# Relative logits in the kernel's memory: stored head by head, with pads of a full tile, and read back by one transfer for each query tile

## The chip, the cores and the metric

The kernel runs on 8 cores of one Trainium2 chip. All cores run the same program, each on its own half of one batch element. The metric is device time in microseconds (us) of the slowest core, taken as the median of the runs. TensorE does the matrix products (PE, its weight loads PEld), VectorE (DVE), ScalarE (ACT) and GpSimd (POOL) the work on elements, SyncE (SP) issues the transfers. TensorE's clock has two levels, which the profile shows as a granted clock of 1.00 (2.4 GHz) and 0.50 (1.2 GHz).

## The reference

A block `x + 0.5 ffn(norm x)`, then `x + attention(norm x)`, then `x + 0.5 ffn(norm x)`, on x of shape (4, 512, 128). The FFN is a mixture of 8 experts of width 352 (two of them weighted in for each token) and a shared one of width 192. The attention has 16 heads of width 8 and learned relative positions that reach 99 tokens to each side:

```
q4 = q_pos.reshape(L, -1, H, HD)
logits = jnp.einsum('lbhd,hmd->lbhm', q4, used)          # m: 199 distances, zero rows beyond
logits = logits.at[:, :, :pad_len].add(-NEG)             # beyond the reach: + (-NEG), NEG = 1e8
logits = logits.at[:, :, -pad_len:].add(-NEG)
...                                                      # shifted so that row q starts at its own distance
pos = _rel_pos_logits(q_pos, rel_emb).reshape(b, H, n, n)
probs = jax.nn.softmax(logits + pos, axis=-1)
```

Through the reshapes of the reference, `q_pos` for the relative part comes from other tokens than q for the products with k; the kernel calls these tokens "afar". Keys beyond the reach get no weight, so each query tile needs only a window of keys.

## The kernel before

Each core owns 256 queries (two tiles of 128, `QT = 2`) and sees 356 keys (`NK`, with a halo of 100). The activations lie with features on the partitions during the FFN and with queries on the partitions in the attention. All engines walk one list, `STEPS`, written out by `all_steps`; each engine picks its kinds of step from it, so the order of the list is the order of each engine.

The list runs through these stages. Job 0 is the first FFN on the 356 tokens of "afar" and halo; job 1 the first FFN on the core's own 256 tokens; then norm, q, k and v of these (a serial chain), the 32 (tile, head) pairs of the attention in 8 groups of four, and job 2, the second FFN. An FFN job has `NU` = 24 rounds: in each, six products for the two up projections in split fp32 (L983, L984, L987), the activation (L825, ScalarE, into `th`), the product with it (L697, VectorE, into `g`), the expert's weight (L549, POOL) and the down product (L1020), some rounds behind.

The relative logits are made during job 1, once q of the "afar" tokens is there. In each of eight rounds two steps `piece` follow the round's own work: TensorE multiplies q of one tile with the 200 columns of two heads (L1071), and ScalarE copies the 2 x 199 results from PSUM into `rl` (L901). `rl` has a row for each query of the tile, laid out as (j, column, r), where head = 4 j + r: neighbouring elements belong to four different heads, and a copy writes every fourth element. On both sides of the 199 columns lie 16 and 15 pad columns, which POOL sets to -1e8 (`pad`, L556 and L557). When a j is complete (two pieces), SP writes its rows, 3,680 bytes for each query, to the scratch tensor `rel_rows` in memory, with a row step that is one column longer than a row (L500). Read back with a row step of exactly a row, the rows come out shifted by one column for each query. That shift is the skew the reference makes with its reshapes.

SP reads it back (L511) in groups of 16 queries: since the pads are only 16 wide, a group of 16 rows shares one window of 215 columns, and eight transfers for each tile put these windows into `band`, at the window's own place. What no transfer writes is -1e8 beforehand: POOL sets all of `band` in nine steps `clear` (L565). `band` shares its memory with the FFN's whole weights (`w1`, `w3`), which are dead once their low parts are made; eight of the nine sets wait for that. `s_sk` counts the landed reads, `s_rw` the landed writes, and a piece of the second tile waits for the write of the same j of the first.

In the heads, TensorE makes the products of q and k for a head (`dot`, L1092), and VectorE adds the head's part of the band to them, writes the scores and their maximum (`score`, L740); every second head is then shifted by its maximum on VectorE (L748), the others on POOL (L570). TensorE turns the scores (L1105), ScalarE takes the exponential (L908), and TensorE multiplies with v (L1127). The band operand of L740, `skew[qt][:, h // 4, :, h % 4]`, has a step of four elements. The first tile has 228 keys in its window, the second 328. Between the heads stand the steps of the first tile's way out (`oback`, `onorm` with the reciprocal L755, `oturn`, `oproj`, and the residual add L763).

Of the kernel before, what the change touches and what calls it, by code (L numbers as in the profile page):

```python
# [84 lines left out]
GROUP = 16  # L85
QL = GROUP
QP = QL + NREL + QL - 1
ROW = H * QP
QS = P * (ROW + 4)
QW = NREL + GROUP  # L90

# [10 lines left out]
CLEAR_PARTS = 8  # L102
CLEAR_AT = [(2 * WUP, BAND_AT[-1])] + [(2 * WUP * i // CLEAR_PARTS, 2 * WUP * (i + 1) // CLEAR_PARTS) for i in range(CLEAR_PARTS)]

# [113 lines left out]
def all_steps():  # L218
# [7 lines left out]
    def put(*at):  # L226
        for i, kind in at:
            rounds[i].append(kind)


    put((0, ("clear", 0)), (5, ("stat", 1, 0)), (6, ("stat", 1, 1)), (7, ("variance", 1)), (10, ("rsqrt", 1)), (11, ("scale", 1)),
        (12, ("flip", 1)), (12, ("flip_high", 1)), (13, ("flip_low", 1)), (13, ("whole", 1)),
        (16, ("relr", 0)), (18, ("relr", 1)), (20, ("relr", 2)), *[(21 + i, ("relr", 3 + i)) for i in range(4)],
        *[(13 + 2 * i, ("pick_of", i)) for i in range(NJ + 1)], (30, ("pad",)))
    spread_out([("clear", i + 1) for i in range(CLEAR_PARTS)], rounds, 20, 20 + 13)

# [76 lines left out]
def build_program(nc):  # L313
# [13 lines left out]
    with ExitStack() as ctx:  # L327
# [15 lines left out]
        skew = [band[:, BAND_AT[qt]:BAND_AT[qt + 1]].rearrange("p (j w r) -> p j w r", j=NJ, r=4) for qt in range(QT)]  # L343
# [32 lines left out]

        rl = sb("rl", [P, NJ, QP, 4])
        rel, rel_rest, rel_high, rel_split = (rl[:].rearrange("p j q r -> p (j q r)")[:, i * NJ * RW:(i + 1) * NJ * RW] for i in range(4))
# [86 lines left out]
        def piece_move(m):  # L465
            j, row = m % PAIRS // 2, 2 * (m % 2)
            return (rl[:, j, QL:QL + NREL, row:row + 2].rearrange("p w r -> p r w"),
                    bank[:, misc_bank("piece", m), 0:2 * RW].rearrange("p (r w) -> p r w", r=2)[:, :, 0:NREL])
# [10 lines left out]
        def _(sp):  # L479
# [15 lines left out]
            sp.wait_ge(s_pad, 2)  # L495
            for qt in range(QT):
                for j in range(NJ):
                    sp.wait_ge(s_rl, qt * PAIRS + 2 * j + 2)
                    dst = bass.AP(scratch.tensor, scratch.offset + qt * QS + j * 4 * QP, [[ROW + 4, P], [1, 4 * QP]])
                    sp.dma_start(dst, rl[:, j].rearrange("p q r -> p (q r)")).then_inc(s_rw[qt][j], 16)  # L500
            sp.wait_ge(s_neg, len(CLEAR_AT))
            for qt in range(QT):
                for written in s_rw[qt]:
                    sp.wait_ge(written, 16)
                for a in range(P // GROUP):
                    c0 = max(GROUP * a, WIN_AT[qt])
                    width = GROUP * a + QW - c0
                    src = bass.AP(scratch.tensor, scratch.offset + qt * QS + GROUP * a * (ROW + 4) + 4 * (QL - 1 + c0 - GROUP * a),
                                  [[ROW, GROUP], [4 * QP, NJ], [1, 4 * width]])
                    dst = skew[qt][GROUP * a:GROUP * (a + 1), :, c0 - WIN_AT[qt]:c0 - WIN_AT[qt] + width, :]  # L510
                    sp.dma_start(dst.rearrange("p j w r -> p j (w r)"), src).then_inc(s_sk[qt], 16)  # L511
# [6 lines left out]
        def _(pool):  # L518
# [7 lines left out]

            nc.gpsimd.memset(v[:], 1.0).then_inc(s_ones, 1)
# [24 lines left out]
            def pad():  # L552


                pool.wait_ge(s_relr, 7)
# [3 lines left out]
            def clear(i):  # L559

                if i == 1:

                    for done in s_wlo:
                        pool.wait_ge(done, len(PARTS))
                nc.gpsimd.memset(band[:, CLEAR_AT[i][0]:CLEAR_AT[i][1]], NEG).then_inc(s_neg, 1)  # L565

# [6 lines left out]
            for kind, *i in STEPS:  # L573
                if kind == "rsqrt":
                    rsqrt(*i)
                    if i[0] == 3:

                        pool.wait_ge(s_wide, 16)
                        pool.wait_ge(s_add, len(JOBS[0]) + len(JOBS[1]))
                        nc.gpsimd.tensor_tensor(xb[:], x[:, 0:QT, :], bp.unsqueeze(1).broadcast_to([P, QT, D]),  # L580
                                                ALU.add).then_inc(s_xb, 1)
                        fill(1)
                if kind == "low_part":
                    low_weights(*i)
                if kind == "weigh":
                    weigh(*i)
                if kind == "pad":
                    pad()
                    pool.wait_ge(s_pick_of, NJ)
                    fill(0)  # L590
                if kind == "clear":
                    clear(*i)
                if kind == "low" and i[0] % 2:
                    low(*i)

        @block.vector
        def _(dve):
# [133 lines left out]
            def score(n):  # L731
                qt, h = divmod(n, H)
                k0, count = KEYS[qt]
                if h == 0:
                    dve.wait_ge(s_sk[qt], 16 * (P // GROUP))
                    dve.wait_ge(s_fill, FILLS)
                if n >= min(SC_RING):
# [3 lines left out]
                                               skew[qt][:, h // 4, :, h % 4], 1.0, -3e38, ALU.add, ALU.max,  # L741
# [49 lines left out]
        def _(act):  # L791
# [103 lines left out]
            def piece(m):  # L895
# [3 lines left out]
                act.wait_ge(s_pad, 2)  # L899
# [316 lines left out]
```

## Time and profile before

| what | value |
|---|---|
| median of 3 runs | 191.99 us (191.76 to 192.21) |
| the profiled execution | 192.32 us, span of its slowest core (core 1) 190.5 us |
| spans of the eight cores | 185.7 to 190.5 us |
| busy share of the span, core 1 | PE 87%, PEld 72%, DVE 51%, ACT 50%, POOL 45% |
| the chain that ended last | PE 68%, DVE 8%, issue 8%, ACT 5%, DMA 4%, POOL 2% |
| of it, the copies into `rl` (L901) | 2% |
| of it, the scores (L740) | 1% and 1% |
| `th` (L825), 72 of them | 418 ns each |
| writes to `rel_rows` | 8 of 460 KB, 2.9 us to landing |
| reads from it | 16 of 115 to 215 KB; the 9 of 215 KB take 13.5 us to landing |

The page's section on busy time gives shares of the whole span; the stages differ, so a stretch has to be read by itself. The chain is followed back from the last instruction: what stands in it is what the end waited for. The profile is one execution of the eight-core program, and rows are of core 1, the slowest, where nothing else is said. A time to landing counts from the issue, so transfers queued behind others show long ones.

### The profile page before, as it was taken

What the parts mean: (1) busy time and instruction counts of PE and PEld (TensorE: products, weight loads), DVE (VectorE), ACT (ScalarE), POOL (GpSimd) and SP (SyncE); (2) the same over time, 40 slices, a digit from 0 to 9 for tenths busy, and PEclk for the clock granted to TensorE, in tenths of its full rate; (3) what the DMA queues carried; (4) which work ended last, traced back from release to release, by engine and by line L of the source; (5) the groups of instructions that cost most, each with busy time, mean ns of one, the idle gap of its engine ahead of it and who ended that gap; (6) DMA issues with size and microseconds to landing.
All of it is one profiled execution on the core that took longest, in us unless ns stands there. A gap on an engine that the chain in (4) does not pass through costs nothing.

```text
span 190.5 us, 3337 instructions; the slowest of 8 cores (185.7 to 190.5 us)
## 1 busy us (share of the span) xinstructions
PE 165.6 (87%) x1090; PEld 136.7 (72%) x1090; DVE 96.5 (51%) x279; ACT 94.6 (50%) x221; POOL 85.8 (45%) x117
## 2 busy tenths in 40 slices
PE   0395999999999999999996869999649789999992
PEld 0293988888888799877985735556426579999981
DVE  1428544746998384122315596797481139223331
ACT  3246257577844355999722424345235315464430
POOL 3283387747899765434413022132130010766560
PEclk9999589999999999999999995557996999999998
DMA  5999940000000000065699999000000000000000
GB/s 103 249 298 327 325 156 3 0 3 0 0 5 0 0 0 3 16 281 230 265 143 133 130 131 129 5 0 3 0 0 3 0 2 0 5 0 0 3 2 28
DMA packets 7009, 14.20 MB, mean 75 GB/s; under 512 B 976, under 2 KB 3856, under 8 KB 6864
## 3 DMA queue, kind: packets, MB, share of 16 engines
q1 hardware_dynamic: 6704, 13.88, 30.0%
q8 instruction: 9, 0.15, 0.4%
q10 hardware_dynamic: 288, 0.11, 0.2%
q14 instruction: 8, 0.07, 0.2%
HBM read 10.09 MB, written 3.90 MB: 73 GB/s over the span
## 4 chain that ended last, share of the span: by engine, by line
PE 68%; DVE 8%; issue 8%; ACT 5%; DMA 4%; SPq 3%; POOL 2%; DVEq 0%; ACTq 0%; POOLq 0%
PE bank L1020 16%; PE bank L983 10%; PE bank L987 9%; PE bank L984 9%; PE bank L1105 7%; DMA band<-w_in 4%; PE bank L1002 4%; PE bank L1127 3%; PE bank L1092 2%; ACT rl L901 2%; DVE weight L740 1%; PE bank L1071 1%; PE bank L1054 1%; DVE sc L740 1%; PE bank L948 1%
## 5 line engine op out<-in xcount | busy, mean ns | idle before, releaser
L549 POOL TENSOR_TENSOR g<-g,weight 128x256 f32<-128x256 f32 (+1 forms) x66 | 53.7, 832 | 42.8 <-DVE g L697 17.6
L983 PE MATMUL bank<-xhi,w_hi 128*128 128x256 f32 (+1 forms) x144 | 56.4, 392 | 3.3 <-DVE g L697 2.3
L697 DVE TENSOR_TENSOR g<-th,bank 128x256 f32<-128x256 f32 (+1 forms) x66 | 29.5, 452 | 45.2 <-ACT th L825 42.7
L825 ACT ACTIVATE th<-bank 128x256 f32<-128x256 f32 (+1 forms) x72 | 29.8, 418 | 39.4 <-PE bank L987 37.8
L1020 PE MATMUL bank<-g,w 128*128 128x256 f32 (+1 forms) x144 | 47.5, 415 | 0.1
L987 PE MATMUL bank<-xlo,w_hi 128*128 128x256 f32 (+1 forms) x144 | 44.2, 307 | 0.0
L984 PE MATMUL bank<-xhi,w_lo 128*128 128x256 f32 (+1 forms) x144 | 44.1, 306 | 0.0
L983 PEld LDWEIGHTS bank<-xhi,w_hi 128*128 128x128 f32 x144 | 28.3, 197 | 8.3 <-DVE g L697 2.8
L984 PEld LDWEIGHTS bank<-xhi,w_lo 128*128 128x128 f32 x144 | 28.3, 197 | 3.3 <-issue 0.4
L987 PEld LDWEIGHTS bank<-xlo,w_hi 128*128 128x128 f32 x144 | 28.0, 194 | 0.1
L1020 PEld LDWEIGHTS bank<-g,w 128*128 128x128 f32 x144 | 22.7, 191 | 1.6 <-POOL g L549 0.8
L908 ACT ACTIVATE g<-bank 128x256 f32<-128x256 f32 (+1 forms) x32 | 13.4, 437 | 18.0 <-PE bank L1105 17.1
L536 POOL TENSOR_TENSOR rstd<-ve,mhalf 128x3 f32<-128x3 f32 (+2 forms) x6 | 4.2, 708 | 22.4 <-DVE ve L614 22.4
L740 DVE CUSTOM_DVE_ANT_0 weight<-bank,band 128x328 f32<-128x328 f32 x16 | 11.3, 747 | 5.5 <-PE bank L1092 5.5
L901 ACT COPY rl<-bank 128x398 f32<-128x398 f32 x16 | 12.8, 915 | 0.1
L570 POOL TENSOR_SCALAR weight<-weight,smax 128x328 f32<-128x328 f32 x8 | 4.9, 613 | 14.7 <-DVE smax L740 14.7
L960 PE MATMUL bank<-ident,xn 128*128 128x128 f32 x7 | 1.9, 351 | 10.7 <-DVE xn L623 10.6
L1127 PE MATMUL bank<-g,v 128*32 128x128 f32 (+1 forms) x160 | 11.0, 359 | 0.0
L1002 PE MATMUL bank<-ident,spread 128*128 128x128 f32 x56 | 10.7, 288 | 0.0
L948 PE MATMUL bank<-ident 128*128 128x128 f32 x77 | 10.6, 274 | 0.0
L570 POOL TENSOR_SCALAR sc<-sc,smax 128x228 f32<-128x228 f32 x8 | 3.8, 475 | 14.9 <-DVE smax L740 14.9
L799 ACT CAST w_hi<-band 128x384 fp32r<-128x384 f32 (+3 forms) x16 | 7.7, 507 | 4.7 <-DMA band<-w_in 4.6
(104 smaller groups left out, 226.3 us busy)
## 6 DMA issues: line engine op xcount, KB each, us to landing
rel_rows<-rl SPq DMA_DIRECT2D x8, 460.0 KB, 2.9
band<-rel_rows SPq DMA_DIRECT2D x9, 215.0 KB, 13.5
band<-w_in SPq DMA_DIRECT2D x10, 192.0 KB, 6.9
sc<-pick_in SPq DMA_DIRECT2D x1, 1024.0 KB, 11.7
w<-w_in SPq DMA_DIRECT2D x2, 384.0 KB, 8.2
band<-w_in SPq DMA_DIRECT2D x2, 256.0 KB, 7.7
w<-w_in SPq DMA_DIRECT2D x1, 512.0 KB, 9.7
band<-w_in SPq DMA_DIRECT2D x2, 224.0 KB, 8.8
```

Source lines behind the costliest of these rows:

```text
L549: nc.gpsimd.tensor_tensor(gc[0:m, at, 0:w], g[0:m, n % G_RING, 0:w], weight[0:m, UNITS[u][0][0], 0:w], ALU.mult).then_inc(s_gc, 1)
L697: nc.vector.tensor_tensor(to, th[0:m, n % TH_RING, 0:w], h3, ALU.mult).then_inc(s_g, 1)
L740: nc.vector.tensor_tensor_reduce(scored(n), bank[:, DOT_BANK + n % ROWS_OF_HEADS, 0:count], skew[qt][:, h // 4, :, h % 4], 1.0, -3e38, ALU ...
L825: nc.scalar.activation(th[0:m, n % TH_RING, 0:w], bank[0:m, b1, c1:c1 + w], ACT.Silu).then_inc(s_th, 1)
L901: nc.scalar.copy(*piece_move(m)).then_inc(s_rl, 1)
L908: nc.scalar.activation(pT[:, n % PT_RING, 0:w], bank[:, TURN_BANK + n % 2, 0:w], ACT.Exp, scale=-1.0).then_inc(s_pT, 1)
L983: mm(out, hi_w[:, cols], hi_x, start=True, stop=False)
L984: mm(out, lo_w[:, cols], hi_x, start=False, stop=False)
L987: ins = mm(out, hi_w[:, cols], lo_x, start=False, stop=True)
L1002: ins = nc.tensor.transpose(bank[:, b, i * P:(i + 1) * P], comb[:, i, e:e + 1].broadcast_to([P, P]), ident[:])
L1020: mm(bank[:, Y_BANK, 0:w], w2[0:m, u, :], hidden, start=(u == 0), stop=(u == NU - 1)).then_inc(s_y, 1)
L1127: ins = mm(bank[VW * row:VW * (row + 1), O_BANK[part], j * P:(j + 1) * P], v[0:m, kt, n % H, :], pT[0:m, n % PT_RING, kt * P:(kt + 1) * P] ...
```

## The change

The scratch row of a query now holds head after head, each with 128 pad columns, 199 logits and 128 pad columns. `rl` holds the 199 columns of each head without pads. The pads in memory are written by four transfers (two sides of two tiles) from a piece of `band` that POOL sets to -1e8 at its very start; SP issues them behind the loads. Each j is written as four runs for each query. The band of a tile is then read by a single transfer over 128 partitions and 16 heads, of the window's whole width, so that `band` needs no set. The reads wait for the pads (`s_pad`), for the low parts of all weights (`s_wlo`, until now POOL's wait) and for the writes. The band operand of L740 becomes unbroken. The step `pad` becomes `fill`, which stays with POOL and comes six rounds sooner; it sets only the unused columns of the scores' buffer. The pieces of ScalarE no longer wait for the pads.

```diff
-GROUP = 16
-QL = GROUP
-QP = QL + NREL + QL - 1
+PAD = P
+QP = PAD + NREL + PAD
 ROW = H * QP
-QS = P * (ROW + 4)
-QW = NREL + GROUP
+QS = P * (ROW + 1)
...
-    put((0, ("clear", 0)), (5, ("stat", 1, 0)), ...
+    put((5, ("stat", 1, 0)), ...
-        *[(13 + 2 * i, ("pick_of", i)) for i in range(NJ + 1)], (30, ("pad",)))
-    spread_out([("clear", i + 1) for i in range(CLEAR_PARTS)], rounds, 20, 20 + 13)
+        *[(13 + 2 * i, ("pick_of", i)) for i in range(NJ + 1)], (24, ("fill", 0)))
...
-        skew = [band[:, BAND_AT[qt]:BAND_AT[qt + 1]].rearrange("p (j w r) -> p j w r", j=NJ, r=4) for qt in range(QT)]
+        skew = [band[:, BAND_AT[qt]:BAND_AT[qt + 1]].rearrange("p (h w) -> p h w", h=H) for qt in range(QT)]
...
-        rl = sb("rl", [P, NJ, QP, 4])
+        rl_flat = sb("rl", [P, 4 * NJ * RW]); rl = rl_flat[:, 0:H * NREL].rearrange("p (h w) -> p h w", h=H)
...
-            return (rl[:, j, QL:QL + NREL, row:row + 2].rearrange("p w r -> p r w"),
+            return (rl[:, 4 * j + row:4 * j + row + 2, :],
...
-            sp.wait_ge(s_pad, 2)
+            sp.wait_ge(s_neg, 1)
+            for qt in range(QT):
+                for c0 in (0, PAD + NREL):
+                    dst = bass.AP(scratch.tensor, scratch.offset + qt * QS + c0, [[ROW + 1, P], [QP, H], [1, PAD]])
+                    sp.dma_start(dst, band[:, 2 * WUP:2 * WUP + H * PAD].rearrange("p (h w) -> p h w", h=H)).then_inc(s_pad, 16)
             for qt in range(QT):
                 for j in range(NJ):
                     sp.wait_ge(s_rl, qt * PAIRS + 2 * j + 2)
-                    dst = bass.AP(scratch.tensor, scratch.offset + qt * QS + j * 4 * QP, [[ROW + 4, P], [1, 4 * QP]])
-                    sp.dma_start(dst, rl[:, j].rearrange("p q r -> p (q r)")).then_inc(s_rw[qt][j], 16)
-            sp.wait_ge(s_neg, len(CLEAR_AT))
+                    dst = bass.AP(scratch.tensor, scratch.offset + qt * QS + 4 * j * QP + PAD, [[ROW + 1, P], [QP, 4], [1, NREL]])
+                    sp.dma_start(dst, rl[:, 4 * j:4 * j + 4, :]).then_inc(s_rw[qt][j], 16)
+            for done in s_wlo:
+                sp.wait_ge(done, len(PARTS))
+            sp.wait_ge(s_pad, 16 * 2 * QT)
             for qt in range(QT):
                 for written in s_rw[qt]:
                     sp.wait_ge(written, 16)
-                for a in range(P // GROUP):
-                    ...
-                    sp.dma_start(dst.rearrange("p j w r -> p j (w r)"), src).then_inc(s_sk[qt], 16)
+                src = bass.AP(scratch.tensor, scratch.offset + qt * QS + PAD - 1 + WIN_AT[qt], [[ROW, P], [QP, H], [1, KEYS[qt][1]]])
+                sp.dma_start(skew[qt], src).then_inc(s_sk[qt], 16)
...
+            nc.gpsimd.memset(band[:, 2 * WUP:2 * WUP + H * PAD], NEG).then_inc(s_neg, 1)
             nc.gpsimd.memset(v[:], 1.0).then_inc(s_ones, 1)
...
-                nc.gpsimd.memset(rl[:, :, 0:QL, :], NEG).then_inc(s_pad, 1)
-                nc.gpsimd.memset(rl[:, :, QL + NREL:QP, :], NEG).then_inc(s_pad, 1)
...
-                nc.gpsimd.memset(band[:, CLEAR_AT[i][0]:CLEAR_AT[i][1]], NEG).then_inc(s_neg, 1)
...
-                    dve.wait_ge(s_sk[qt], 16 * (P // GROUP))
+                    dve.wait_ge(s_sk[qt], 16)
...
-                                               skew[qt][:, h // 4, :, h % 4], 1.0, -3e38, ALU.add, ALU.max,
+                                               skew[qt][:, h, :], 1.0, -3e38, ALU.add, ALU.max,
...
-                act.wait_ge(s_pad, 2)
```

## Rows read from the trace of the kernel before

**Rows 1.** The cores: span and mean granted clock, of the slowest and the quickest

```profile
core 1: 190.5 us, clock 0.924
core 3: 185.7 us, clock 0.966
```

**Rows 2.** The page's 40 slices of 4.76 us: granted clock, busy tenths of the transfers

```profile
PEclk9999589999999999999999995557996999999998
DMA  5999940000000000065699999000000000000000
```

**Rows 3.** Busy us (count) of PE, PEld, DVE, ACT, POOL; clock; DMA; cores 1, 3

```profile
60.00:77.00 17.00, 17.00 (x118) 15.21 (x117) 9.10 (x27) 8.35 (x24) 11.34 (x18) 1.00 0.00 1
77.00:94.00 17.00, 16.49 (x106) 14.16 (x106) 4.11 (x11) 16.41 (x31) 7.23 (x10) 1.00 0.49 195
118.00:124.00 6.00, 6.00 (x48) 3.36 (x48) 3.54 (x13) 2.28 (x7) 0.95 (x2) 0.50 0.18 25
...
118.00:124.00 6.00, 5.75 (x58) 3.25 (x50) 5.94 (x21) 2.50 (x9) 2.19 (x4) 1.00 0.00 1
```

**Rows 4.** Groups by shape, core 1: busy us, mean ns of one, idle before

```profile
L901 ACT COPY rl<-bank 128x398 f32<-128x398 f32 x16 | 12.8, 915 | 0.1
L845 ACT COPY weight<-bank 128x256 f32<-128x256 f32 x16 | 5.9, 367 | 0.0
L893 ACT CAST q<-bank 128x512 fp32r<-128x512 f32 x2 | 1.2, 587 | 1.4 <-PE bank L1055 1.4
L740 DVE CUSTOM_DVE_ANT_0 sc<-bank,band 128x228 f32<-128x228 f32 x16 | 8.3, 559 | 2.0 <-PE bank L1092 1.9
L740 DVE CUSTOM_DVE_ANT_0 weight<-bank,band 128x328 f32<-128x328 f32 x16 | 11.3, 747 | 5.5 <-PE bank L1092 5.5
L697 DVE TENSOR_TENSOR g<-th,bank 128x256 f32<-128x256 f32 x44 | 18.2, 419 | 32.6 <-ACT th L825 32.5
L697 DVE TENSOR_TENSOR g<-th,bank 128x356 f32<-128x356 f32 x22 | 11.3, 519 | 12.5 <-ACT th L825 10.2 <-POOL g L549 2.3
L1071 PEld LDWEIGHTS bank<-relr,q_afar 128*128 128x128 f32 x16 | 3.0, 188 | 2.2 <-ACT rl L901 1.9
```

**Rows 5.** Timeline of TensorE, core 1: start us, us; first and last piece rounds

```profile
77.42 0.71 PE L1071 MATMUL bank<-relr,q_afar 128*128 128x400 f32 x2
78.92 0.74 PE L1071 MATMUL bank<-relr,q_afar 128*128 128x400 f32 x2
...
91.58 0.40 PE L1054 MATMUL bank<-hi,pick_of 128*128 128x100 f32 x1
```

**Rows 6.** Timeline of VectorE in the heads, core 1

```profile
109.93 0.55 DVE L740 CUSTOM_DVE_ANT_0 sc<-bank,band 128x228 f32<-128x228 f32 x1 [0.28 <-PE bank L1092]
...
122.98 0.74 DVE L740 CUSTOM_DVE_ANT_0 weight<-bank,band 128x328 f32<-128x328 f32 x1 [1.35 <-PE bank L1092]
...
131.37 0.75 DVE L740 CUSTOM_DVE_ANT_0 weight<-bank,band 128x328 f32<-128x328 f32 x1 [1.22 <-PE bank L1092]
...
134.63 0.26 DVE L755 RECIPROCAL orec<-bank 128x16 f32<-128x16 f32 x1
```

**Rows 7.** Transfers of rel_rows, core 1: writes and reads; two reads in 97.8:98.9

```profile
L500 SPq DMA_DIRECT2D rel_rows<-rl x8: 319/320/331, 80.0 to 93.3; - x8
...
L511 SPq DMA_DIRECT2D band<-rel_rows x2: 578/582/587, 97.6 to 98.2; - x2
DMA to landing us min/median/max: 8.3/8.8/9.3
```

**Rows 8.** Packets of core 1, from 6 to 14 and from 93 to 120 us

```profile
DMA packets 1552, 2.18 MB, mean 272 GB/s; under 512 B 159, under 2 KB 1353, under 8 KB 1552
...
DMA packets 1445, 3.68 MB, mean 136 GB/s; under 512 B 281, under 2 KB 345, under 8 KB 1443
```

**Rows 9.** Timeline of POOL at the start, core 1

```profile
0.76 1.38 POOL L527 MEMSET v<- 128x1536 f32 x1
5.25 0.87 POOL L536 TENSOR_TENSOR rstd<-ve,mhalf 128x3 f32<-128x3 f32 x1 [3.12 <-DVE ve L614]
```

More of the change, by code:

```diff
@@ L100 @@
 FILLS = sum((k0 > 0) + (k0 + count < KEY_TILES[qt] * P) for qt, (k0, count) in enumerate(KEYS))
-CLEAR_PARTS = 8
-CLEAR_AT = [(2 * WUP, BAND_AT[-1])] + [(2 * WUP * i // CLEAR_PARTS, 2 * WUP * (i + 1) // CLEAR_PARTS) for i in range(CLEAR_PARTS)]
 VW = 32
@@ L228, in put @@
             rounds[i].append(kind)
-    put((0, ("clear", 0)), (5, ("stat", 1, 0)), (6, ("stat", 1, 1)), (7, ("variance", 1)), (10, ("rsqrt", 1)), (11, ("scale", 1)),
+    put((5, ("stat", 1, 0)), (6, ("stat", 1, 1)), (7, ("variance", 1)), (10, ("rsqrt", 1)), (11, ("scale", 1)),
         (12, ("flip", 1)), (12, ("flip_high", 1)), (13, ("flip_low", 1)), (13, ("whole", 1)),
         (16, ("relr", 0)), (18, ("relr", 1)), (20, ("relr", 2)), *[(21 + i, ("relr", 3 + i)) for i in range(4)],
-        *[(13 + 2 * i, ("pick_of", i)) for i in range(NJ + 1)], (30, ("pad",)))
-    spread_out([("clear", i + 1) for i in range(CLEAR_PARTS)], rounds, 20, 20 + 13)
+        *[(13 + 2 * i, ("pick_of", i)) for i in range(NJ + 1)], (24, ("fill", 0)))
     end = NU + DOWN_LAG
@@ L375, in build_program @@
         v = sb("v", [P, 3, H, VW])
-        rl = sb("rl", [P, NJ, QP, 4])
-        rel, rel_rest, rel_high, rel_split = (rl[:].rearrange("p j q r -> p (j q r)")[:, i * NJ * RW:(i + 1) * NJ * RW] for i in range(4))
+        rl_flat = sb("rl", [P, 4 * NJ * RW]); rl = rl_flat[:, 0:H * NREL].rearrange("p (h w) -> p h w", h=H)
+        rel, rel_rest, rel_high, rel_split = (rl_flat[:, i * NJ * RW:(i + 1) * NJ * RW] for i in range(4))
         sc = [sb("sc0", [P, SC_RING[0], KEY_TILES[0] * P]),
@@ L550, in weigh @@
                                         ALU.mult).then_inc(s_gc, 1)
-            def pad():
-                pool.wait_ge(s_relr, 7)
-                nc.gpsimd.memset(rl[:, :, 0:QL, :], NEG).then_inc(s_pad, 1)
-                nc.gpsimd.memset(rl[:, :, QL + NREL:QP, :], NEG).then_inc(s_pad, 1)
[L559 to L564, printed above, removed]
-                nc.gpsimd.memset(band[:, CLEAR_AT[i][0]:CLEAR_AT[i][1]], NEG).then_inc(s_neg, 1)
             def low(n):
@@ L586, in _ @@
                     weigh(*i)
-                if kind == "pad":
-                    pad()
+                if kind == "fill" and i[0] == 0:
                     pool.wait_ge(s_pick_of, NJ)
                     fill(0)
-                if kind == "clear":
-                    clear(*i)
                 if kind == "low" and i[0] % 2:
```

5 lines of the change are left out of this document (removed).

## The prediction

> **What bounds the kernel now.** I read the profile in this order. First the cores, because the time is that of the slowest: core 1 takes 190.5 us at a mean granted clock of 0.924, core 3 takes 185.7 us at 0.966 [rows 1]. Then the page's slices: on core 1 the clock is low in four of them, 114 to 133 us, and the transfers stand still from about 28 to 76 us [rows 2]. Then the busy time by stretch. The FFN of job 1 is TensorE's: 17.00 us busy of 17 from 60 to 77 us. From 77 to 94 us the relative logits are woven in, and ScalarE is busy for 16.41 of 17 us; TensorE falls just short of full. From 94 us a serial chain (drain, norm, q and k) runs until the heads begin. In the heads two regimes show. At clock 0.50 TensorE has 6.00 us of 6 and VectorE 3.54; on core 3, at clock 1.00 in the same stretch, VectorE has 5.94 of 6 and TensorE no longer sets the pace [rows 3]. After the heads TensorE has it again, and nothing of the change lies there.
>
> **The copies of the logits (L901).** They write every fourth element of `rl`; after the change they write two runs of 199. One now takes 915 ns for 398 elements. Copies of ScalarE into unbroken rows take 367 ns for 256 and 587 for 512 [rows 4], that is 0.86 ns an element, so 398 should take 367 + 142 x 0.86 = 489 ns. That is 16 x 0.42 = 6.8 us off ScalarE. What of it lies on the path is read from TensorE. Each of eight rounds holds two piece products. The first round, which waits for no copy, takes 78.92 - 77.42 = 1.50 us; all eight and the halo projection (two short products, which I put at 0.24 us) take 91.58 - 77.42 = 14.16 us. At 1.50 us each they would take 12.24, so **1.9 us** are ScalarE's [rows 5]. The waits say the same from the other side: the weight loads of the pieces were idle for 2.2 us, 1.9 of it for L901 [rows 4]. Bounds: 0 (the copy is no shorter) and 2.2 (all of that idle time). After it a round is TensorE's: ScalarE would have 2 x 0.49 us and one `th` of about 0.4, against 1.50.
>
> **The scores (L740).** Their second operand now has a step of four elements and becomes unbroken. They take 559 ns for 228 columns and 747 for 328, 1.88 ns a column, where a product of VectorE with one operand in PSUM and unbroken rows takes 419 ns for 256 and 519 for 356, 1.00 ns a column [rows 4]. No row shows L740 on unbroken rows: it may be slow by itself, saving 0, or run at 1.00 ns, saving 0.88 x 228 = 0.20 us and 0.88 x 328 = 0.29 us. I take the second: the ScalarE copy with the same step costs about 1.9 ns an element too ((915 - 150) / 398, where 150 is the fixed part of 367 - 256 x 0.86), so the step and not the operation is what both share.
>
> The Trainium skill (SBUF — State Buffer, Door 1: The DMA port swizzle) says that accesses to the same 16-byte line of SBUF run at full rate and each crossing to a new line pays. Four fp32 elements are such a line, so by the page each element of `rl` and of the band crosses one; by it the saving would be the full one, without it the scores' part could be nothing.
>
> On the path: at the start of the heads VectorE leads, its first four scores go one after another from 109.93 us and the first transposes wait for them: 4 x 0.20 = **0.8 us**. Between 114 and about 131 us the clock is low and TensorE is full, so shorter scores give nothing there. After it, at clock 0.93 to 1.00, two groups of four scores stand in the chain: the one from 131.37 until the reciprocal at 134.63 [rows 6], and the next, which the residual add waits for. Each would give 4 x 0.29 = 1.2 us. I count one, **1.2 us**, since a lead of 2.7 us won earlier puts the other before the point at which the clock comes back. Bounds: 0 and 0.8 + 2.4 = 3.2 (with the second group at the start shortened too, 4.0).
>
> **The transfers.** Each write of a group becomes 512 pieces of 796 bytes, 32 for each of 16 engines, where it was 128 of 3,680. Two reads take the place of 16: 2,048 pieces of 912 bytes (1.87 MB), 2,048 of 1,312 (2.69 MB), together 4.56 MB where it was 3.15. Now 16 reads are issued over 10 us, each to only 16 partitions; the eighth is issued at 98.2 and lands 9.3 us later, at 107.5, which is 2.4 before the first score [rows 6, 7]. In that stretch the engines are busy throughout with 2.5 KB pieces and move 136 GB/s, while the weight loads, to all 128 partitions and in 1.4 KB pieces, move 272 GB/s in a stretch just as full [rows 8]. So the old reads are limited by something other than the size of their pieces, and I take the spread over partitions. At 272 GB/s the new reads take 6.9 and 9.9 us. The last write is issued at 93.3 now [rows 7], and would be at 91.0 (1.9 earlier, and 0.4 for the last copy). Read 0 then lands near 101, read 1, which waits for the last write, near 111. They are needed at about 108.0 and 120 (109.93 - 1.9, and 122.98 - 1.9 - 0.8), so they are **hidden**. All else in SP's queue, the output, comes 70 us later.
>
> The upper bound of a piece: the 1,552 packets of the loads in 8 us are 97 for each engine, 82 ns each if the cost went by the piece and not by the byte [rows 8].
>
> The Trainium skill (DMA: Bandwidth & Descriptors, How a descriptor splits into AXI transactions) speaks against the change: a piece that does not start on a 256-byte boundary fetches from the boundary below. By it I estimate, for 912 bytes at starts 4 bytes apart, up to 8 beats on top of 29, which makes read 0 about 8.8 us instead of 6.9; still hidden.
>
> **The pads** move from POOL's sets of the row ends of `rl` and the nine sets of the band to four transfers of 2,048 pieces of 512 bytes (4.2 MB). SP issues them behind the last weight load at about 15 us, and they run when the weights are in, near 28 us. At 272 GB/s they take 15 us, at 82 ns a piece 512 x 0.082 = 42 us, done by 70; the next transfer is issued near 79 [rows 2, 7]. Cost **0**, by the cover of that idle stretch. POOL loses its sets, nine of the band and two of `rl`; POOL was not what TensorE waited for from 28 to 77 us, where TensorE is full, so this is 0. The new set of 2,048 columns stands at POOL's start: 1,536 columns take 1.38 us, so about 1.8 us; the set of `v` then ends near 4.0, and the first `rstd` starts at 5.25 after a wait of 3.12 [rows 9]. Nothing is late. At the other end, if it were put behind 1.2 us more, the first norm would be late by that.
>
> **Sum.** 1.9 + 0.8 + 1.2 = 3.9 us off the profiled execution's 192.32 us (span 190.5 and 1.8 around it) is 188.4; the median of the runs is 0.33 lower, so **188.1 us**.
>
> **Rivals.**
> (a) The forecast, 188.1, by its bounds 186.0 to 189.6. Chance 0.50.
> (b) L740 is slow by itself. Only the copies gain: 192.0 - 1.9 = 190.1. For it: no row has that operation unbroken. Against it: the equal price of the step on ScalarE. 0.12.
> (c) The other side: the reads keep their old rate, because it comes from reading short runs at odd addresses of memory and not from the 16 partitions. At 136 GB/s read 0 takes 13.7 us and lands near 107, just in time; read 1 takes 19.8 more and lands near 127, where the second tile's scores want it at 120. That is 6 to 7 us late: 194.5. It decides from the point at which 4.56 MB don't pass between 93.4 and 120 us, a rate of 171 GB/s; the profile's own reads are below it, its weight loads above. 0.11.
> (d) The cost goes by the piece: at 82 ns, eight writes of 32 pieces take 21 us, from 79 to about 100, the first read 10.5 more with its start, near 112, 4 us late; 192.1. Against it: the pieces of the weight loads carry 1.4 KB in those 82 ns, so bytes explain them as well. 0.06.
> (e) The clock. Core 3 shows 1.00 where core 1 shows 0.50, and is 4.8 us shorter [rows 1, 3]. The low stretch sets in after the thin stretch from 94 to 112 us; with TensorE fed sooner it could be shorter on all eight cores, and VectorE's lead would then count in full: 185.0. 0.11. Or it comes as often and cuts into more work, one to four us more than the forecast, around 191: 0.10. One core of eight in the long stretch is enough for this.
>
> The time is that of (a). What a measurement can tell from no change is about 0.2%, 0.4 us. The range 185.4 to 192.3 leaves out (c) and the ends of (e), together a little under 0.2. Faster: (a), (b) but 0.01, (e) short, half of (e) long, half of (d): 0.50 + 0.11 + 0.11 + 0.05 + 0.03 = 0.80. Slower: (c), half of (d) and part of (e) long: 0.11 + 0.03 + 0.02 = 0.16. Same: 0.04.
>
> **What would show it.** L901 near 0.49 us and ScalarE under 12 us of the 17 from 77 to 94; eight rounds in about 12.3 us. L740 near 0.36 and 0.46 us. Read 0 landing 8 to 10 us after its issue; no idle time of L740 put down to a transfer. Pads done before 70 us. The first score near 108 us. The forecast is wrong if L740 stays at 559 ns, if VectorE's first score waits for a transfer, or if the low clock lasts on the slowest core for much more or less than now, four slices of 4.8 us.

## The result, and the profile after

The changed kernel takes 204.89 us (median of 4, 202.15 to 206.08), the kernel before 192.1 beside it: ratio 1.055, 95% interval 1.044 to 1.066. It is slower by 5.5%; the forecast was 188.1 us in 185.4 to 192.3. Medians here are over all executions of a kernel, while ratios and their intervals leave out disturbed ones (one die long at a lower clock, or over 1.5% above the fastest) where a kernel has others, so that the two need not agree; the profiled execution of the changed kernel, with a span of 203.9 us at a mean clock of 0.905, is such a one.

First the page's slices, on core 6, the slowest (one slice is 5.1 us), and the chain; the first two lines answer to [rows 2]:

```profile
PEclk9999999999999999955695899855799699999998
DMA  4999999999999999994698999300000000000000
GB/s 104 213 328 308 326 195 75 79 77 71 76 74 75 81 67 111 106 98 43 146 79 98 197 301 299 114 0 0 3 0 0 3 2 0 3 2 0 3 0 26
...
PE 60%; DMA 16%; DVE 7%; issue 6%; SPq 4%; ACT 4%; POOL 1%; POOLq 0%; DVEq 0%; ACTq 0%
PE bank L998 14%; DMA rel_rows<-rl 12%; PE bank L961 9%; PE bank L965 8%; PE bank L962 8%; PE bank L1083 6%; DMA band<-w_in 4%; PE bank L980 3%; PE bank L1105 3%; PE bank L1070 2%; SPq L499 1%; SPq L481 1%; PE bank L1032 1%; PE bank L926 1%
```

The stretch in which the transfers stood still, 28 to 76 us, is now full, and at only 75 GB/s. Before, DMA was 4% of the chain; now it is 16%, and 12 of these are one thing, the writes of the logits. Then the stretches (busy us and count of PE, PEld, DVE, ACT and POOL; then clock, DMA share, GB/s), which answer to [rows 3]:

```profile
60.00:77.00 17.00, 17.00 (x120) 15.54 (x119) 8.76 (x26) 10.36 (x28) 8.12 (x12) 1.00 1.14 75
77.00:94.00 17.00, 5.52 (x37) 4.96 (x35) 1.27 (x3) 3.66 (x9) 3.41 (x5) 0.79 1.04 100
94.00:106.00 12.00, 8.98 (x42) 7.30 (x42) 1.59 (x4) 4.25 (x11) 2.16 (x3) 0.73 0.64 93
118.00:124.00 6.00, 4.12 (x30) 3.31 (x28) 2.60 (x10) 1.94 (x5) 1.79 (x4) 1.00 1.01 286
```

Until 77 us nothing is lost: TensorE is busy for 17.00 of 17 us while the pads are written. Between 77 and 94 us it is busy for 5.52 of 17. From 118 to 124 us the second read moves 286 GB/s. The groups by shape say who waited, and answer to [rows 4]:

```profile
L719 DVE CUSTOM_DVE_ANT_0 weight<-bank,band 128x328 f32<-128x328 f32 x16 | 7.3, 496 | 7.0 <-PE bank L1070 7.0
L1049 PE MATMUL bank<-relr,q_afar 128*128 128x400 f32 x16 | 7.3, 516 | 14.0 <-ACT rl L879 13.9
L879 ACT COPY rl<-bank 128x398 f32<-128x398 f32 x16 | 7.1, 495 | 22.6 <-DMA rel_rows<-rl 22.2 <-PE bank L1049 0.3
L719 DVE CUSTOM_DVE_ANT_0 sc<-bank,band 128x228 f32<-128x228 f32 x16 | 5.7, 391 | 2.8 <-PE bank L1070 2.8
```

The copies are at 495 ns (L901 was 915) and the scores at 391 and 496 (L740 was 559 and 747). But the copies were kept 22.2 us by the writes, and the products behind them 13.9. The chain and ScalarE's timeline give the place, and the transfers of `rel_rows` (L494 the pads, L499 the logits, L507 the reads) the cause; they answer to [rows 7]. The first line gives start, length and what stood in the chain:

```profile
82.88 24.84 DMA rel_rows<-rl
```

```profile
79.87 0.50 ACT L879 COPY rl<-bank 128x398 f32<-128x398 f32 x1
...
95.10 0.89 ACT L879 COPY rl<-bank 128x398 f32<-128x398 f32 x2 [13.85 <-DMA rel_rows<-rl]
```

```profile
L499 SPq DMA_DIRECT2D rel_rows<-rl x8: 359/360/3442, 76.1 to 108.7; - x8
L494 SPq DMA_DIRECT2D rel_rows<-band x4: 497/14402/16929, 15.5 to 44.9; - x4
L507 SPq DMA_DIRECT2D band<-rel_rows x2: 518/552/587, 109.3 to 117.4; - x2
```

A j is complete every 1.50 us. The first tile's four are written from 76.1 us on, and the second tile's first copy, which overwrites the first j of `rl`, waits until that write has landed, at 95.0. In 77 to 94 us the writes move 100 GB/s; four of them are 1.63 MB, 16.3 us. SP issues its last write at 108.7 us instead of 93.3, the reads at 109.3 and 117.4, and the first score starts at 127.75 us where it was 109.93 [rows 6]. So 17.8 us were lost before the heads, and 4.4 of them come back behind (the span grew by 13.4). The cores differ: ScalarE's wait for the writes is between 11.3 and 22.5 us on the eight, 18.0 in the mean, and core 6 is one of the three with the longest.

### The profile page after: what moved, and what is told of

The parts are those of the page before. It is cut to its first block, busy times and chain, and to the rows that moved or that the text cites. A ratio compares the mean times of both kernels' runs of the same rounds, so it can differ in the third digit from the quotient of the medians.

```text
span 203.9 us, 3308 instructions; the slowest of 8 cores (191.8 to 203.9 us)
## 1 busy us (share of the span) xinstructions
PE 166.3 (82%) x1090; PEld 138.3 (68%) x1090; DVE 87.5 (43%) x279; ACT 90.2 (44%) x221; POOL 78.7 (39%) x107
## 4 chain that ended last, share of the span: by engine, by line
PE 60%; DMA 16%; DVE 7%; issue 6%; SPq 4%; ACT 4%; POOL 1%; POOLq 0%; DVEq 0%; ACTq 0%
PE bank L998 14%; DMA rel_rows<-rl 12%; PE bank L961 9%; PE bank L965 8%; PE bank L962 8%; PE bank L1083 6%; DMA band<-w_in 4%; PE bank L980 3%; PE bank L1105 3%; PE bank L1070 2%; SPq L499 1%; SPq L481 1%; PE bank L1032 1%; PE bank L926 1%; DVE xn L602 1%
## 5 line engine op out<-in xcount | busy, mean ns | idle before, releaser
L546 POOL TENSOR_TENSOR g<-g,weight 128x256 f32<-128x256 f32 (+1 forms) x66 | 53.0, 819 | 64.5 <-DVE g L676 25.7
L998 PE MATMUL bank<-g,w 128*128 128x256 f32 (+1 forms) x144 | 48.7, 425 | 0.1
L998 PEld LDWEIGHTS bank<-g,w 128*128 128x128 f32 x144 | 23.4, 197 | 1.6 <-POOL g L546 0.8
L886 ACT ACTIVATE g<-bank 128x256 f32<-128x256 f32 (+1 forms) x32 | 13.2, 437 | 16.0 <-PE bank L1083 15.4
L1049 PE MATMUL bank<-relr,q_afar 128*128 128x400 f32 x16 | 7.3, 516 | 14.0 <-ACT rl L879 13.9
L879 ACT COPY rl<-bank 128x398 f32<-128x398 f32 x16 | 7.1, 495 | 22.6 <-DMA rel_rows<-rl 22.2
L1049 PEld LDWEIGHTS bank<-relr,q_afar 128*128 128x128 f32 x16 | 3.5, 217 | 15.9 <-ACT rl L879 15.4
L528 POOL TENSOR_TENSOR w_lo<-band,w_hi 128x384 fp32r<-128x384 f32 (+3 forms) x8 | 8.5, 1069 | 5.8 <-ACT w_hi L778 5.8
L719 DVE CUSTOM_DVE_ANT_0 weight<-bank,band 128x328 f32<-128x328 f32 x16 | 7.3, 496 | 7.0 <-PE bank L1070 7.0
L926 PEld LDWEIGHTS bank<-ident 128*128 128x128 f32 x77 | 9.2, 145 | 1.4 <-issue 0.9
L980 PE MATMUL bank<-ident,spread 128*128 128x128 f32 x56 | 10.0, 272 | 0.0
## 6 DMA issues: line engine op xcount, KB each, us to landing
rel_rows<-rl SPq DMA_DIRECT2D x8, 398.0 KB, 17.2
band<-rel_rows SPq DMA_DIRECT2D x1, 2624.0 KB, 13.2
band<-rel_rows SPq DMA_DIRECT2D x1, 1824.0 KB, 13.1
```

Of the source, the lines that this page charges most:

```text
L546: nc.gpsimd.tensor_tensor(gc[0:m, at, 0:w], g[0:m, n % G_RING, 0:w], weight[0:m, UNITS[u][0][0], 0:w], ALU.mult).then_inc(s_gc, 1)
L886: nc.scalar.activation(pT[:, n % PT_RING, 0:w], bank[:, TURN_BANK + n % 2, 0:w], ACT.Exp, scale=-1.0).then_inc(s_pT, 1)
L926: nc.tensor.transpose(bank[:, b, 0:P], ident[:], ident[:])
L980: ins = nc.tensor.transpose(bank[:, b, i * P:(i + 1) * P], comb[:, i, e:e + 1].broadcast_to([P, P]), ident[:])
L998: mm(bank[:, Y_BANK, 0:w], w2[0:m, u, :], hidden, start=(u == 0), stop=(u == NU - 1)).then_inc(s_y, 1)
```

## The experiments

All ratios are against the kernel before, run on the same chips; its median lay between 191.4 and 192.4 us.

**1. The layout alone.** The kernel before, with `rl`, scratch and band laid out head by head; the narrow pads inside the rows, its 3,680-byte writes and its 16 reads to 16 partitions stay.

```diff
-QS = P * (ROW + 4)
+QS = P * (ROW + 1)
...
-        rl = sb("rl", [P, NJ, QP, 4])
+        rl = sb("rl", [P, H, QP])
...
-                    dst = ... [[ROW + 4, P], [1, 4 * QP]])
+                    dst = ... [[ROW + 1, P], [1, 4 * QP]])
```

> The kernel before with the head-by-head layout alone: rl and band by head, pads of 16 columns inside rl, rows written in runs of 3,680 bytes, eight reads for each tile to 16 partitions as before, but each in 256 runs of 860 bytes where it was 64 of 3,440. No pads in memory, no short writes. If the whole loss of the change is the short writes and the copies and scores gain as measured (L879 495 ns, L719 391 and 496 ns in the changed kernel), it takes 188 to 189.5 us. Rival: the reads to 16 partitions get slower with their shorter runs (now 136 GB/s); then the first score waits for a transfer, and the time is 190 us or more.

Measured: 187.55 us, ratio 0.978 (0.967 to 0.989). The gain that the forecast worked out for the layout, -2%, is real. Two things in its trace are new. The reads, now at odd addresses but still to 16 partitions, move 143 GB/s from 92 to 112 us, as before [rows 8], where the one read over 128 partitions moved 286. And the writes move 260 GB/s; their single packets of 3,680 bytes take 238 ns in the median (188 to 242 over the eight cores) where they took 144 on every core:

```profile
DMA packets 940, 3.12 MB, mean 260 GB/s; under 512 B 96, under 2 KB 96, under 8 KB 938
```

Their size is the same. The row step was a multiple of 16 bytes and is now 4 bytes off one, and the writes follow each other every 1.5 us where it was 1.9. The scores waited 3.0 us for the reads behind them.

**2. Pads in long runs.** In the changed kernel, each tile is first filled with -1e8 in three runs of 9.7 KB a query; the logits' writes stay as they are.

```diff
-                for c0 in (0, PAD + NREL):
-                    dst = ... [[ROW + 1, P], [QP, H], [1, PAD]])
+                dst = ... [[ROW + 1, P], [2427, 3], [1, 2427]])
```

> The changed kernel with the pads written as whole rows of the scratch tensor: 128 rows x 3 runs of 9.7 KB for each tile, 7.5 MB in 768 pieces instead of 4.2 MB in 8,192, at the same addresses, whose rows start 4 bytes apart. The writes of the logits stay 796-byte pieces and wait for the pads. Theory 'short writes': the pads pass at about 270 GB/s, in under 30 us, done by 60 us, though they are 1.8 times the bytes; the logits' writes alone stay slow, 3 to 4 us each where a round pair gives 1.6, so the pieces of the second tile still wait some us: 194 to 199 us. Theory 'bytes written to memory': the pads take 1.8 times the 60 us of now and the time is over 220 us. Theory 'odd addresses of any length': the pads stay at 75 GB/s, 100 us, again over 220 us.

Measured: 198.65 us, ratio 1.032 (1.021 to 1.044). The pads now move at 239 GB/s and are done by about 57 us, far ahead of the first write at 81.1. The copies wait all the same:

```profile
L878 ACT COPY rl<-bank 128x398 f32<-128x398 f32 x16 | 7.1, 494 | 14.3 <-DMA rel_rows<-rl 13.9
```

So on the slowest cores 13.9 of the 22.2 us belong to the writes of the logits by themselves; the pads, still under way when these begin, account for the rest. Over the eight cores it is 2.2 to 13.9 us, 8.4 in the mean, of 18.0: about half.

**3. The pads alone.** The four pad transfers of the change added to the kernel before, into a tensor of their own.

```diff
+            for qt in range(QT):
+                for c0 in (0, 327):
+                    dst = bass.AP(other.tensor, ... + c0, [[16 * 455 + 1, P], [455, H], [1, P]])
+                    sp.dma_start(dst, band[:, 2 * WUP:2 * WUP + H * P]...)
```

> The kernel before, unchanged, with the changed kernel's four pad transfers added: 8,192 pieces of 512 bytes at rows 4 bytes apart, into a tensor of their own that nothing reads. It shows what the pads cost alone. Theory 'short unaligned writes': 75 GB/s, from 28 to about 88 us; the writes of the logits, issued from 80 us, queue behind them, the second tile's pieces wait for the first landing until about 90 us, and the rest goes at its old rate: 195 to 200 us. If the queue let later transfers pass, or the pads only suffered from neighbours that share lines with logits, it is 192.

Measured: 191.87 us, ratio 1.001 (0.996 to 1.005). From 30 to 72 us they move 85 GB/s:

```profile
GB/s 97 263 292 311 321 276 87 89 83 89 80 88 87 94 76 27 43 275 228 251 147 135 128 133 125 1 0 3 0 0 3 0 2 0 5 0 0 3 2 28
DMA packets 6941, 3.58 MB, mean 85 GB/s; under 512 B 57, under 2 KB 6936, under 8 KB 6936
```

They end in the slice of 71 to 76 us and the first write is issued at 79.5, so they cost nothing, with only a few us to spare. The 195 to 200 us expected did not come, since the pads were done by 76 us and not by 88. Logits next to the pads in memory are not what makes them slow either: here there are none, and they move 85 GB/s.

**4. Aligned runs.** In the changed kernel each head gets 208 columns instead of 199 and the row step becomes a multiple of 64 bytes, so that every run written starts and ends on a 64-byte boundary (832 bytes for the logits). The read's row step is still one column less, so the skew is kept. GpSimd sets the nine spare columns once.

```diff
-QP = PAD + NREL + PAD
-ROW = H * QP
+CORE = 208
+QP = PAD + CORE + PAD
+ROW = H * QP + 16 - 1
...
+                    pool.wait_ge(s_relr, 7)
+                    nc.gpsimd.memset(rl[:, :, NREL:CORE], NEG).then_inc(s_neg, 1)
```

> The changed kernel with every run of the scratch tensor, pads and logits, starting and ending on a 64-byte boundary: logits written 208 columns wide (9 of them -1e8), row step a multiple of 64 bytes. The same number of pieces, 512 and 832 bytes. Theory 'broken lines' (a piece that covers part of a 64-byte line costs a read and a write of it): pads at 250 GB/s or more, done before 50 us, writes landing in 3 to 4 us, time 187.5 to 189.5 us. Theory 'price by the piece' (a write costs some 110 ns however it lies): pads until about 88 us as now, time 202 to 205 us. Larger lines (256 or 512 bytes) would leave it in between.

Measured: 187.38 us, ratio 0.973 (0.964 to 0.981). No engine waits for a transfer of `rel_rows`. But the set stands in round 24, ahead of what it waits for, and GpSimd stood for it:

```profile
POOL rl L572 <- DVE relr L763: 6.1, 1, 6.1
```

**5. The same with the set in round 30.**

> The third experiment again, but POOL sets the 9 edge columns of rl at round 30, where the kernel before set its pads, and not at round 24, where POOL stood 6.1 us behind VectorE's making of relr and the first write was issued about 3 us later than with the layout alone (80.3 against 77.4 us). If that stand cost time on the path it takes 1 to 3 us less than the third experiment: 184.5 to 186.5 us. If TensorE was covered by work made ahead, the same 187.4.

Measured: 186.8 us, ratio 0.957 (0.948 to 0.965), the profiled execution 182.34 us. Median and ratio lie far apart, since the ratio rests on two of the six executions (182.34 and 183.33) and three took 186.7 to 187.4; the size of its gain rests on little, its rates don't. Its lines, against those of the changed kernel above:

```profile
PEclk9999699999999999999999997599997999999998
DMA  3999999992000000058879990000000000000000
```

```profile
L500 SPq DMA_DIRECT2D rel_rows<-rl x8: 359/360/360, 77.5 to 88.3; - x8
L495 SPq DMA_DIRECT2D rel_rows<-band x4: 536/3779/11467, 15.9 to 31.6; - x4
L508 SPq DMA_DIRECT2D band<-rel_rows x2: 359/896/1432, 88.9 to 93.4; - x2
```

The pads from 30 to 40 us, and the stretch that answers to TensorE's loss:

```profile
DMA packets 5349, 2.73 MB, mean 273 GB/s; under 512 B 42, under 2 KB 5348, under 8 KB 5348
```

```profile
77.00:94.00 17.00, 17.00 (x118) 16.15 (x117) 5.28 (x14) 11.75 (x30) 8.45 (x12) 1.00 0.74 221
```

The same number of pieces, the pads' as long as before and the logits' a little longer: the pads at 273 GB/s instead of 76; a write lands 3.0 us after its issue instead of 17.2; TensorE is full from 77 to 94 us.

**6. Pads inside the rows of SBUF.** Each j is written as one run for each query, of 5,232 bytes at odd addresses and with the sets in round 24, then of 5,376 bytes on 64-byte boundaries with the sets in round 30 (the last j has 512 bytes more). Neighbouring heads share their pads, and no pad is written in advance.

```diff
-                    dst = ... [[ROW + 1, P], [QP, 4], [1, NREL]])
-                    sp.dma_start(dst, rl[:, 4 * j:4 * j + 4, :]).then_inc(s_rw[qt][j], 16)
+                    w = JW if j == NJ - 1 else 4 * QP
+                    dst = ... [[ROW + 1, P], [1, w]])
+                    sp.dma_start(dst, rows[j][:, 0:w]).then_inc(s_rw[qt][j], 16)
```

> Pads of 128 columns kept, but between neighbouring heads shared and set inside the SBUF rows, so that each write of the logits carries them in one run of 5.2 KB for each query (5.4 MB in all, 1,024 pieces), and no pad transfer is left; one read for each tile as in the changed kernel. Theory 'short writes': writes at about 400 GB/s, 1.7 us of transfer each, reads at 270 to 300 GB/s, all hidden: 187.5 to 189.5 us, a version faster than both. Theory 'odd addresses of any length': each write at 75 GB/s takes 9 us, and the time is over 220 us.

> The fourth experiment with every run on 64-byte boundaries (5,376-byte runs, row step a multiple of 64 bytes) and with POOL's sets of rl at round 30 instead of 24. Theory 'broken lines': a long run breaks only two lines of some 80, so alignment gives little to its rate beyond what the fourth experiment had (about 270 GB/s with stretches at 400), at most a return to the 400 to 430 GB/s of the kernel before; transfers hidden, and 184.5 to 187.5 us once POOL no longer stands at round 24. If the fourth experiment's loss was in the transfers and not at POOL, it stays near 192.

Measured: odd, 192.95 us, ratio 1.000 (0.993 to 1.007), with 4.0 us of the copies' time lost to the writes and 5.9 of GpSimd's to the set; aligned, 183.41 us, ratio 0.959 (0.953 to 0.966), with five of six executions between 182.3 and 184.2. The writes from 85 to 100 us of the first and 78 to 90 us of the second:

```profile
DMA packets 740, 3.53 MB, mean 235 GB/s; under 512 B 78, under 2 KB 78, under 8 KB 739
```

```profile
DMA packets 795, 3.91 MB, mean 326 GB/s; under 512 B 80, under 2 KB 80, under 8 KB 794
```

The two kernels differ in two things, so the 4% between them is not the addresses' alone. The odd one lies above the 187.5 to 189.5 us that were expected of it, the aligned one below its 184.5 to 187.5. Packets of the first took 280 ns in the median in the stretch shown, those of the second, though longer, 218.

**7. Which boundary.** Experiment 5 with other steps: 200 columns a head (32 bytes), 204 (16 bytes), 202 (8 bytes). The diff is against experiment 5.

```diff
-CORE = 208
+CORE = 200
-ROW = H * QP + 16 - 1
+ROW = H * QP + 8 - 1
```

> The fifth kernel with runs on 32-byte boundaries instead of 64: logits 200 columns wide, 456 columns for a head, row step a multiple of 32 bytes, so that of the heads every other one starts in the middle of a 64-byte line. The same number of pieces. If memory takes lines of 32 bytes without a penalty, it takes the same time as the fifth. If the line is 64 bytes, half of the runs break two lines each: pads at about 110 to 130 GB/s, done near 65 to 70 us, writes of the logits at 130 to 150 GB/s, 2.7 to 3.2 us each where a group gives 3: 187 to 191 us.

> The kernel of the change with every run in memory on a 16-byte boundary (204 columns for each head, row step of 29,456 bytes; rows stay one column apart by the read's row step), runs of 512 and 816 bytes. Theory (what the writes need is a start on a boundary wider than 4 bytes; the 3,680-byte writes of the kernel before start on 16-byte boundaries and moved over 400 GB/s): pads at about 265 GB/s, done by about 42 us, packets of 512 bytes near 29 ns; logits writes above 300 GB/s; about 185.5 us, ratio 0.976 as with 32-byte boundaries. Rival (short runs need 32 bytes): 512-byte packets near 100 ns, the pads over 50 us long at 75 to 85 GB/s, the logits writes near 100 GB/s with waits of ScalarE on them, 198 to 205 us.

> The same with runs on 8-byte boundaries (202 columns for each head, row step of 29,320 bytes), runs of 512 and 808 bytes. Theory (any boundary of 16 bytes or more is enough, 8 is not): 512-byte packets near 100 ns, pads at 75 to 90 GB/s until about 75 us, logits writes near 100 GB/s, 200 to 205 us. Rival (only the 4-byte starts are slow): packets of 512 bytes near 29 ns, pads done by about 42 us, 185 to 187 us. A price in between (50 to 60 ns) would say that the cost follows the share of starts off a wider boundary.

Measured: 185.54 us, ratio 0.976 (0.968 to 0.985), for 32 bytes; 188.1, 0.979 (0.968 to 0.989), for 16; 192.74, 1.005 (0.999 to 1.011), for 8. The first two ratios are weak, and nothing below rests on them. Neither side of the last two expectations held: the rate goes down in steps. The pads while they run alone, in order 32, 16 and 8 bytes (10, 20 and 32 us of each), and the changed kernel's (46 us):

```profile
DMA packets 5178, 2.63 MB, mean 263 GB/s; under 512 B 35, under 2 KB 5178, under 8 KB 5178
```

```profile
DMA packets 4764, 2.44 MB, mean 122 GB/s; under 512 B 38, under 2 KB 4761, under 8 KB 4761
```

```profile
DMA packets 5577, 2.87 MB, mean 90 GB/s; under 512 B 48, under 2 KB 5573, under 8 KB 5573
```

```profile
DMA packets 6763, 3.48 MB, mean 76 GB/s; under 512 B 52, under 2 KB 6759, under 8 KB 6759
```

Sixteen engines share these packets, so one 512-byte piece takes 16 x 10 / 5178 us = 31 ns in the mean, and 67, 92 and 109 ns. The 92 takes in the last us, in which the pads run out; from 36 to 60 us it is 4,503 packets at 96 GB/s, 85 ns. Now count the 32-byte units that a piece fills only in part. On 32-byte boundaries there are none. On 16-byte boundaries half of the pieces start in the middle of a unit and have two, one in the mean; on 8 bytes three quarters have two, 1.5; on 4 bytes seven eighths, 1.75. The extra time is 36 / 1.0, 54 / 1.5 and 78 / 1.75 ns: 36, 36 and 45 ns for each unit filled in part. These are means over a long stretch, not the time of each piece: in the changed kernel half of the 796-byte packets of core 6 took 38 ns or less, as aligned ones do, and others up to 2.1 us.

**8. An end off the boundary.** If that is the rule, a piece that starts on a boundary and ends off it pays for one unit. The right pads are made 136 columns wide and the 199 logits written over their first columns; all runs start on 32 bytes, and the logits' 796 bytes end inside a unit. The second kernel also puts the sources in SBUF on such boundaries.

```diff
-                for c0 in (0, PAD + NREL):
+                for c0, w in ((0, PAD), (QP - RPAD, RPAD)):
...
+            sp.wait_ge(s_pad, 16 * 2 * QT)
```

> As the kernel with 32-byte boundaries, but the right pads are 136 columns wide (544 bytes) and the 199 logits are written over their first columns, so no set of GpSimd and no wait of ScalarE is added. Every run starts on a 32-byte boundary; the logits' runs are 796 bytes and end in the middle of a 32-byte unit, and in SBUF their sources start at multiples of 796 bytes. Theory A (only where a run starts counts): pads done by about 43 us, 796-byte packets near 38 ns as with 800, logits writes above 300 GB/s, no wait of ScalarE on them, about 185 us, ratio 0.975. Theory B (each unit written in part costs, at the end as at the start): pads as fast, but all 2,048 runs of a tile have one such end; at some 70 ns for each beside the 38, the logits writes go at about 115 GB/s, and it takes 190 to 196 us. Rival C (a source in SBUF at an odd address costs): the same as B here, and it goes away in the next kernel.

> The same, with the 199 columns of each head in SBUF at a step of 200, so that the sources start on 32-byte boundaries too; the runs written are still 796 bytes. Theory A: as before it, about 185 us. Theory B: the 796-byte packets stay near 110 ns in the mean, 190 to 196 us. Rival C: packets near 38 ns, writes above 300 GB/s, about 185 us.

Measured: 187.75 us, ratio 0.982 (0.973 to 0.991), and 188.17, 0.982 (0.975 to 0.990). The pads are fast. Packets of 796 bytes take 97 and 90 ns in the mean on the slowest cores (68 to 97 and 68 to 94 over the eight), packets of 800 bytes 39 to 40 in experiment 7. A packet's own time overlaps with others'. By the count of experiment 7, with the 2,864 packets of 77 to 90 us, it is 16 x 13 / 2864 us = 73 ns, some 34 above an aligned one. The sources make no difference that shows; the end does. ScalarE waits for the writes again, at starts where experiment 5 and the 32-byte kernel had no such wait:

```profile
who waited for it (us, times):
  ACT rl L880: 4.0, 4
...
DMA to landing us min/median/max: 5.5/12.1/20.4
```

The rate of the first of these two kernels from 77 to 90 us, in 40 slices of 0.33 us:

```profile
GB/s 328 340 306 243 164 152 145 122 186 154 176 130 154 159 137 152 132 189 127 164 189 105 206 132 179 167 145 135 137 154 171 125 201 122 196 147 175 132 179 184
```

The first write, 512 pieces with one such end each, passes as fast as an aligned one; only what follows it is slow. The 16- and 8-byte kernels begin in the same way, at 324 to 346 GB/s for some 0.7 to 1 us. So a unit filled in part doesn't slow its own piece at once: the price builds up when such writes follow each other without a pause.

The time was below the 190 to 196 us expected of this theory: I had put 70 ns on a unit.

## Why the prediction was wrong

**The step that failed is the price of the written pieces.** In "The transfers" and "The pads" it took 272 GB/s, and as "the upper bound of a piece" 82 ns, from the loads. But the loads read from memory, in pieces of 512 to 3,072 bytes. The writes of the change start one column further for each query, on any multiple of 4 bytes, and their 512-byte pieces took 109 ns, above the bound: the pads went at 76 GB/s and not 272. Odd addresses were weighed for the reads alone (rival c), where they cost nothing: 286 GB/s. No row bore on such a write: the old ones are long and start on multiples of 16 bytes, and nothing in the trace of before showed a short one at all, so the bound should have been open upwards.

**The wait was looked for in the wrong place.** Rival (d) had the mechanism, pieces instead of bytes, but followed it to the first score only, 4 us late, and gave 192.1 us and a chance of 0.06. The nearer wait is ScalarE's: a copy of the second tile needs the write of the same j four rounds earlier, 6 us. On the slowest cores a write that lands in 3.0 us is hidden (experiment 5), writes of 9 us cost ScalarE 3.8 to 4.6 us (experiments 7 and 8), of 13 us 7.0 (8 bytes), of 17 us 22.2. And since a j is complete every 1.50 us, writes below 407 KB / 1.5 us = 272 GB/s fall behind with each round.

**"Pads done before 70 us, cost 0"** was half right. Alone, they end by about 76 us and cost nothing (experiment 3). In the changed kernel the writes of the logits queue up behind their end, and the copies wait 8.3 us more than with fast pads (22.2 against 13.9; in the mean of the eight cores 18.0 against 8.4).

**What held.** The copies: 495 ns, forecast 489. The rounds of TensorE without waits: all eight take 12.3 us in experiment 5, as forecast. The scores saved 168 and 251 ns of 200 and 290; "slow by itself" (rival b) is out. The reads are fast, up to 286 GB/s, but land after 13.1 and 13.2 us, not 8 to 10. In the changed kernel no score of core 6 waited for one, while on five other cores one or two did, for 0.3 to 4.9 us; with aligned writes (experiments 5 and 6) none did on any core. A read at odd addresses to 16 partitions keeps 143 GB/s (experiment 1), so the spread over partitions is what made them fast. The Trainium skill (SBUF — State Buffer, Door 1: The DMA port swizzle) has 16 ports of which a run of 16 neighbouring partitions reaches four by its table; the two rates agree in direction, though not in size, as the old reads overlap. POOL's set at the start takes 1.81 us and the first `rstd` follows after a wait for VectorE, as forecast.

**The size of the gain, once the writes are mended,** was forecast at 3.9 us. The layout alone gave 2.2%, 4.2 us (experiment 1). The aligned kernel of experiment 6 gave 4.1%, some 8 us. Of its span, 180.5 us and so 10.0 shorter than before, 2.4 lie before the first score (107.50 us against 109.93). The other 7.6 lie behind it, where the forecast had 2.0, and two things share them. First, the low clock lasts shorter. Span times (1 - mean clock) is 14.5 us on the slowest core before (0.924) and 3.4 in experiment 6 (0.981). This is the short branch of rival (e), chance 0.11. That TensorE was fed sooner is a likely reason, but no run took it apart. Second, cores that lose the same to the clock are quicker too: behind its first score core 3 of before takes 76.6 us, of which the same product for that stretch is 4.6, and core 3 of experiment 6 takes 72.5, with 4.5. On core 4 it is 79.3 with 9.1 before and 76.1 with 9.0 in the 16-byte kernel. So at an equal clock 3 to 4 us came back and not 2.0, near the prediction's upper bound for the scores (3.2 to 4.0), which counted the second group of four as well; the term of 1.2 us for one group looks too small.

**Open.** The long runs: at 4-byte steps their packets go from 144 to 238 ns for 3,680 bytes, which is more than 1.75 units at 45 ns, while the old rows, half of which start off a 32-byte boundary, show no loss at all. The count of units explains the short pieces, not these. The old rows come in bursts of about 1 us at 360 to 440 GB/s with pauses between them, so they may never have shown it. Whether the memory or the transfer engine takes the extra time wasn't told apart; that the first write passes at the full rate speaks against a fixed time for each piece in the engine. And the distance between the ratios of experiments 5 and 7 (32 bytes), 0.957 and 0.976, is not a finding on alignment: their rates are equal, their medians stand the other way (186.8 and 185.54 us), and of the eight cores of the latter's trace six have spans of 176.2 to 178.7 us, where the former's are 175.9 to 180.3.

## What to carry to other kernels

Price a write to memory by where its pieces start and end, not by its bytes alone: a scratch tensor with a skewed row step can be given one on whole 32-byte units for a spare column or a few in each head, as it is the difference to the reader's step that makes the skew. When a transfer gets slower, look first for whoever wants to overwrite its source, and compare the time until then with that of what is queued. A price taken from reads bounds no write.

## What the runs showed of the hardware

- A short piece (512 to 832 bytes) written to memory costs 31 to 40 ns when it fills whole 32-byte units. When many follow each other it costs, in the mean, 34 to 45 ns more for each unit filled in part, at its start or at its end: 263 GB/s fall to 122, 96 and 76 on 16-, 8- and 4-byte boundaries. After a pause the first 300 to 400 KB pass at the full rate even so. 64-byte boundaries are hardly better than 32 (273 against 263). The Trainium skill (DMA: Bandwidth & Descriptors, How a descriptor splits into AXI transactions) gives a beat of 32 bytes and fetches from 256-byte boundaries; the step at 32 agrees with the first, and for writes no run shows the second.
- The Trainium skill (DMA: Bandwidth & Descriptors, Specifications) puts the smallest transfer for full rate at 512 bytes, with read-modify-write below. Here streams of pieces of 512 and 796 bytes were slow when these filled units in part (76 to 171 GB/s), so size alone didn't save them.
- Reads at odd addresses, 912 and 1,312 bytes into 128 partitions, took 42 and 56 ns in the median in every layout tried; reads of that size at aligned addresses, no run shows.
- The best of the kernels by its median is the one with its pads inside the rows and 64-byte boundaries (experiment 6): 183.41 us, ratio 0.959, where the change as made has 1.055.
